# Second residual inside the convolution, routing scaled by rstd in the matmul, and a folded maximum of k

### What does this kernel compute?

```python
x = x + attention(_gn(x))     # rmsnorm; qkv; softmax(q) over channels of a head, softmax(k) over pixels
                              # with 4 memory columns; context; w_out, bias; rmsnorm
x = x + condconv(_gn(x))

# condconv, for each image b
pooled = mean of each 8x8 cell -> 128 x 4 x 4
y = relu(rconv_w @ pooled + rconv_b)                   # 16 x 16 values
gate = sigmoid(relu(fc_w @ y + fc_b))                  # 3 experts x 128 input channels
w[b] = sum over k of gate[k] * expert_weight[k]        # 128 x 128 x 3 x 3
out[b] = conv3x3(x[b], w[b], padding 1)
```

### Which lines change?

- The convolution's centre tap gets a one added on its diagonal (`filters_centre`), so the products carry the image itself. The image in the convolution has the group mean taken off; ScalarE adds it back as a bias (`gmean2`) when it copies each half from PSUM (`results`, one step later in the numbering). VectorE's `residual2` is gone.
- `routing_products` multiplies the centred cell means, ahead of `rstd` on GpSimd, and `rstd`, broadcast over 128 columns, takes the place of the matrix of ones in the routing matmul. Two convolution products move in front of this matmul.
- The maximum of k over tiles is taken by three pairwise maxima. The maximum over pixels is combined with that of the memory as one column, which is broadcast as the stationary operand against the identity.
- The unrolled part has two steps more, and the loop two steps less.

```diff
-        FIRST, LAST = OLDEST + 2, B - 2
+        FIRST, LAST = OLDEST + 4, B - 2
...
-            def pooled_normalise(b, p):
...
-                nc.gpsimd.tensor_tensor(pooled_n[:, :], pooled_c[:, :], rstd[(p + GAP) % 2][:, 1:2].to_broadcast((128, SP * SP)), ALU.mult).then_inc(pooled_n_done, 1)
...
                 nc.gpsimd.tensor_tensor(route_prod[:, :, :],
                                         rconv_t[:, :].unsqueeze(2).to_broadcast((128, RC, SP * SP)),
-                                        pooled_n[:, :].unsqueeze(1).to_broadcast((128, RC, SP * SP)),
+                                        pooled_c[:, :].unsqueeze(1).to_broadcast((128, RC, SP * SP)),
                                         ALU.mult).then_inc(route_prod_done, 1)
...
             def step(t, p):
+                do(routing_products, t, p, 4)
                 turn(inverse_deviations, t, p, 1)
-                do(pooled_normalise, t, p, 4)
-                do(routing_products, t, p, 4)
...
+            def results(b, p, h):
...
+                act.wait_ge(gmean2_done, b + 1)
+                act.wait_ge(conv_ps, 2 * b + h + 1)
+                if past(b, 2):
+                    act.wait_ge(stored[p], slot_count(b - 2, p))
+                nc.scalar.activation(result[p][:, half(h)], ps_conv[h][:, :], ACT.Identity, bias=gmean2[p][:, :]).then_inc(result_done, 1)
...
                 do(qkv_evacuate, t, p, 2, 4)
                 do(qkv_evacuate, t, p, 2, 5)
+                do(results, t, p, 5, 0)
                 do(qkv_evacuate, t, p, 2, 6)
                 do(qkv_evacuate, t, p, 2, 7)
                 do(filters_high, t, p, 4)
                 do(q_exponent, t, p, 2)
                 do(memk_exponent, t, p, 2)
                 do(k_exponent, t, p, 2)
+                do(results, t, p, 5, 1)
...
-                v.tensor_reduce(k_max_part[:, :], qkv[:, :, HID:2 * HID].rearrange("p t c -> p c t"), AX.X, ALU.max).then_inc(k_part_done, 1)
+                v.tensor_tensor(k_half[:, :, :], k[:, 0:NT // 2, :], k[:, NT // 2:NT, :], ALU.max).then_inc(k_half_done, 1)
+                v.tensor_tensor(k_quarter[:, :, :], k_half[:, 0:NT // 4, :], k_half[:, NT // 4:NT // 2, :], ALU.max).then_inc(k_quarter_done, 1)
+                v.tensor_tensor(k_max_part[:, :], k_quarter[:, 0, :], k_quarter[:, 1, :], ALU.max).then_inc(k_part_done, 1)
...
-                v.scalar_tensor_tensor(k_diag[:, :], ident[:, :], k_max[:, :], memk_diag[:, :], ALU.mult, ALU.max).then_inc(k_diag_done, 1)
+                v.tensor_tensor(k_max_all[:, :], k_max[:, :], memk_max[:, :], ALU.max).then_inc(k_max_all_done, 1)
...
+            def filters_centre(b, p):
+                dve.wait_ge(w_taps_done, b + 1)
+                centre = w_full[:, CO * (TAPS // 2):CO * (TAPS // 2 + 1)]
+                v.tensor_tensor(centre, centre, ident[:, :], ALU.add).then_inc(w_full_done, 1)
+
+            def gn2_mean(b, p):
...
+                v.tensor_scalar(gmean2[p][:, :], nmean[(p + GAP) % 2][:, 1:2], -1.0, None, ALU.mult).then_inc(gmean2_done, 1)
...
-            def residual2(b, p, h):
...
-                v.tensor_tensor(result[p][:, half(h)], ps_conv[h][:, :], x2[p][:, half(h)], ALU.add).then_inc(result_done, 1)
...
-                mm(ps_att[:, 0:HID], ones_r[:, :], k_diag[:, :], start=True, stop=True).then_inc(k_shift_ps, 1)
+                mm(ps_att[:, 0:HID], k_max_all[:, :].to_broadcast((128, 128)), ident[:, :], start=True, stop=True).then_inc(k_shift_ps, 1)
...
-                mm(ps_stat[:, 0:RF], ones[:, :], route_prod[:, :, :].rearrange("p r s -> p (r s)"),
+                mm(ps_stat[:, 0:RF], rstd[(p + GAP) % 2][:, 1:2].to_broadcast((128, 128)), route_prod[:, :, :].rearrange("p r s -> p (r s)"),
...
                 do(outputs, t, p, 2)
+                conv(2)
                 do(routing, t, p, 3)
-                conv(4)
+                conv(2)
```

More of the change, by code:

```diff
@@ L77, in attention_condconv_kernel @@
         zeros = sb("zeros", [128, H])
-        ones_r = sb("ones_r", [128, 128], F32R)
         group_avg = sb("group_avg", [128, 128])
@@ L93, in attention_condconv_kernel @@
         memk_max = sb("memk_max", [128, 1])
-        memk_diag = sb("memk_diag", [128, 128])
         memk_t = sb("memk_t", [MEM, HID])
@@ L107, in attention_condconv_kernel @@
         nmean = [sb(f"nmean{p}", [128, 2]) for p in range(2)]
+        gmean2 = [sb(f"gmean2_{p}", [128, 1]) for p in range(2)]
         dev = sb("dev", [128, 2])
@@ L126, in attention_condconv_kernel @@
         k_max = sb("k_max", [128, 1])
-        k_diag = sb("k_diag", [128, 128], F32R)
+        k_max_all = sb("k_max_all", [128, 1])
+        k_half = sb("k_half", [128, NT // 2, HID])
+        k_quarter = sb("k_quarter", [128, NT // 4, HID])
         k_exp = sb("k_exp", [128, NT, HID])
@@ L149, in attention_condconv_kernel @@
         pooled_c = sb("pooled_c", [128, SP * SP])
-        pooled_n = sb("pooled_n", [128, SP * SP])
         route_prod = sb("route_prod", [128, RC, SP * SP])
@@ L160, in attention_condconv_kernel @@
         gate_n = sb("gate_n", [128, K])
-        w_first = sb("w_first", [128, TAPS * CO])
         w_second = sb("w_second", [128, TAPS * CO])
@@ L173, in attention_condconv_kernel @@
         right_lo = [sb(f"right_lo{p}", [128, H, W], F32R) for p in range(2)]
-        result = [expert_raw[:, :, :].rearrange("o k f -> o (k f)")[:, N * p:N * p + N] for p in range(2)]
+        spare = expert_raw[:, :, :].rearrange("o k f -> o (k f)")
+        result = [spare[:, N * p:N * p + N] for p in range(2)]
+        w_first = spare[:, 2 * N:2 * N + TAPS * CO]
         ps_conv = [psum(f"ps_conv{h}", [128, 512]) for h in range(2)]
@@ L228, in attention_condconv_kernel @@
         k_max_done = sem("k_max_done")
-        k_diag_done = sem("k_diag_done")
+        k_max_all_done = sem("k_max_all_done")
+        k_half_done = sem("k_half_done")
+        k_quarter_done = sem("k_quarter_done")
         k_shift_ps = sem("k_shift_ps")
@@ L261, in attention_condconv_kernel @@
         pooled_c_done = sem("pooled_c_done")
-        pooled_n_done = sem("pooled_n_done")
         route_prod_done = sem("route_prod_done")
@@ L275, in attention_condconv_kernel @@
         w_full_done = sem("w_full_done")
+        w_taps_done = sem("w_taps_done")
+        gmean2_done = sem("gmean2_done")
         w_hi_done = sem("w_hi_done")
@@ L317, in run_steps @@
                 step(i + 1, 1 - FIRST % 2)
-            for t in range(LAST, STEPS):
+            for t in range(LAST, STEPS + 1):
                 step(t, t % 2)
@@ L443, in inverse_deviations @@
                     pool.wait_ge(gate_n_done, j - 1 - GAP)
+                    pool.wait_ge(route_y_ps, j - 1 - GAP)
                 c = columns(j)
@@ L484, in rms2, with routing_products @@
                 nc.gpsimd.tensor_tensor(scale2[:, :], ssq2[:, :], minus_half[:, :], ALU.pow).then_inc(scale2_done, 1)
-            def pooled_normalise(b, p):
+            def routing_products(b, p):
                 if not past(b, 1):
@@ L489, in pooled_normalise @@
                 pool.wait_ge(pooled_c_done, b + 1)
-                pool.wait_ge(rstd_done, b + GAP + 1)
-                nc.gpsimd.tensor_tensor(pooled_n[:, :], pooled_c[:, :], rstd[(p + GAP) % 2][:, 1:2].to_broadcast((128, SP * SP)), ALU.mult).then_inc(pooled_n_done, 1)
-            def routing_products(b, p):
-                pool.wait_ge(pooled_n_done, b + 1)
                 if past(b, 1):
@@ L534, in _ @@
         def _(act):
-            act.wait_ge(pool_zeros, 1)
-            nc.scalar.activation(ones_r[:, :], ones[:, :], ACT.Copy).then_inc(setup_act, 1)
             act.wait_ge(setup_dve, 1)
@@ L622, in filters_first @@
                     act.wait_ge(w_second_done, b)
-                nc.scalar.activation(w_first[:, :], experts[:, 0, :], ACT.Copy, scale=gate_n[:, 0:1]).then_inc(w_first_done, 1)
+                nc.scalar.activation(w_first, experts[:, 0, :], ACT.Copy, scale=gate_n[:, 0:1]).then_inc(w_first_done, 1)
             def filters_high(b, p):
@@ L629, in filters_high @@
                 nc.scalar.activation(w_hi[p][:, :, :].rearrange("p t o -> p (t o)"), w_full[:, :], ACT.Copy).then_inc(w_hi_done, 1)
+            def results(b, p, h):
+                if not past(b, 1):
+                    act.wait_ge(expert_tiles, EXPERT_FILLS)
+                act.wait_ge(gmean2_done, b + 1)
[3 more added lines that the diff above has]
+                nc.scalar.activation(result[p][:, half(h)], ps_conv[h][:, :], ACT.Identity, bias=gmean2[p][:, :]).then_inc(result_done, 1)
             def experts_evacuate():
@@ L678, in constants @@
                 v.tensor_copy(rconv_t[:, :], ps_y[:, 512:512 + RC]).then_inc(setup_dve, 1)
-                dve.wait_ge(setup_act, 2)
+                dve.wait_ge(setup_act, 1)
                 v.tensor_tensor(wqkv_lo[:, :], wqkv_t[:, :], wqkv_hi[:, :].bitcast(F32), ALU.subtract).then_inc(setup_dve, 1)
@@ L688, in constants @@
                 dve.wait_ge(setup_dve, 3)
```

(62 more changed lines are left out.)

### Where does the old version spend its time?

How to read it: one execution, slowest core, us unless ns; L and a number is a source line. 1 busy time by engine, 2 the same in 40 slices (tenths; PEclk the granted TensorE clock), 3 DMA queues, 4 the chain that set the end, 5 groups by cost and what they waited for, 6 DMA issues and landing times.

```text
span 488.7 us, 8419 instructions
## 1 busy us (share of the span) xinstructions
PE 434.4 (89%) x2398; PEld 370.8 (76%) x2398; DVE 384.1 (79%) x754; ACT 276.9 (57%) x828; POOL 244.0 (50%) x244
## 2 busy tenths in 40 slices
PE   2649676899999999999999999999999999998786
PEld 1438565788888878888788888888888888877575
DVE  3461488989798979899898979898989888896631
ACT  2354648384857565766748484757575757643110
POOL 4403436565727365554556573827366665433240
PEclk9986969799999999999999999999999999999899
DMA  7202024241607070524334250707070513233511
GB/s 217 118 0 86 3 86 174 85 175 56 246 1 302 1 274 28 196 105 150 151 119 182 77 223 14 286 0 300 1 270 32 189 70 146 114 114 145 213 46 43
DMA packets 18779, 61.53 MB, mean 126 GB/s; under 512 B 2992, under 2 KB 4032, under 8 KB 18752
## 3 DMA queue, kind: packets, MB, share of 16 engines
q1 hardware_dynamic: 18752, 61.21, 33.2%
HBM read 19.29 MB, written 8.39 MB: 57 GB/s over the span
## 4 chain that ended last, share of the span: by engine, by line
PE 57%; issue 15%; DVE 13%; POOL 8%; ACT 5%; POOLq 1%; DMA 1%; DVEq 0%; ACTq 0%
PE ps_conv L1150 26%; PE ps_att L1088 7%; PE ps_qkv L1068 3%; PE ps_qkv L1070 3%; PE ps_qkv L1069 3%; POOL rstd L445 3%; PE ps_qkv L1104 3%; DVE k_diag L764 2%; PE ps_stat L1127 2%; DVE q_max L779 2%; ACT qkv L570 2%; PE ps_qkv L1055 2%; POOL route_prod L498 2%; POOL pooled_n L491 2%; PE ps_att L1086 1%
## 5 line engine op out<-in xcount | busy, mean ns | idle before, releaser
L570 ACT ACTIVATE qkv<-ps_qkv,scale 128x384 f32<-128x384 f32 x128 | 70.4, 583 | 27.6 <-PE ps_qkv L1070 24.6
L476 POOL TENSOR_TENSOR q_exp<-q_exp,q_rsum 128x1024 f32<-128x1024 f32 x16 | 30.6, 1914 | 88.3 <-DVE q_rsum L800 88.3
L508 POOL TENSOR_TENSOR w_lo<-w_full,w_hi 128x1152 fp32r<-128x1152 f32 x16 | 42.5, 2659 | 55.9 <-ACT w_hi L629 39.5
L582 ACT ACTIVATE q_exp<-q_exp 128x1024 f32<-128x1024 f32 x16 | 17.0, 1061 | 68.1 <-DVE q_exp L786 68.1
L1068 PE MATMUL ps_qkv<-wqkv_hi,x_hi 128*128 128x384 f32 x128 | 45.6, 356 | 5.3 <-ACT qkv L570 4.7
L594 ACT ACTIVATE q_t<-ps_qkv 128x512 f32<-128x512 f32 x32 | 19.1, 597 | 49.0 <-PE ps_qkv L1104 49.0
L1069 PE MATMUL ps_qkv<-wqkv_lo,x_hi 128*128 128x384 f32 x128 | 43.9, 343 | 0.0
L1070 PE MATMUL ps_qkv<-wqkv_hi,x_lo 128*128 128x384 f32 x128 | 43.9, 343 | 0.0
L1150 PE MATMUL ps_conv<-left_hi,w_lo 128*128 128x512 f32 (+1 forms) x96 | 41.3, 431 | 0.0
L1150 PE MATMUL ps_conv<-img_hi,w_hi 128*128 128x512 f32 x96 | 38.0, 396 | 3.7 <-POOL w_lo L508 3.7
L466 POOL TENSOR_TENSOR x_lo<-x,x_hi 128x1024 fp32r<-128x1024 f32 x16 | 38.0, 2375 | 6.3 <-ACT x_hi L559 6.3
(11 more groups left out here) (137 smaller groups left out, 1263.5 us busy)
## 6 DMA issues: line engine op xcount, KB each, us to landing
xa<-in_x_dram SPq DMA_DIRECT2D x16, 512.0 KB, 3.8
xb<-in_x_dram SPq DMA_DIRECT2D x16, 512.0 KB, 4.7
out_dram<-expert_raw SPq DMA_DIRECT2D x16, 512.0 KB, 2.9
left_hi<-img_hi SPq DMA_DIRECT2D x16, 511.5 KB, 2.9
right_hi<-img_hi SPq DMA_DIRECT2D x16, 511.5 KB, 3.7
left_lo<-img_lo SPq DMA_DIRECT2D x16, 511.5 KB, 4.3
right_lo<-img_lo SPq DMA_DIRECT2D x16, 511.5 KB, 4.9
expert_raw<-_conv_expert_weight_dram SPq DMA_DIRECT2D x1, 1728.0 KB, 9.2
```

What stands on the lines that cost most here:

```text
L476: nc.gpsimd.tensor_tensor(q_exp[:, :, :], q_exp[:, :, :], q_rsum[:, :].unsqueeze(2).to_broadcast((128, NT * HEADS, DH)), ALU.mult).then_in ...
L508: nc.gpsimd.tensor_tensor(w_lo[p][:, :, :].rearrange("p t o -> p (t o)"), w_full[:, :], w_hi[p][:, :, :].bitcast(F32).rearrange("p t o -> ...
L570: nc.scalar.activation(qkv[:, t, 0:QKV], ps_qkv[t % 2][:, 0:QKV], ACT.Copy, scale=scale1[:, t:t + 1]).then_inc(qkv_done, 1)
```

### What were the times without the change?

| what | value |
|---|---|
| time, median of 3 | 489.87 us (489.65 to 490.08) |
| profiled execution | 490.54 us, span 488.7 us |
| busy: PE, DVE, ACT, POOL | 434.4, 384.1, 276.9, 244.0 us |
| PE busy in 0 to 75 us, 100 to 400 us, 450 to 489 us | 45.97, 291.96, 28.49 us |
| PE's waits between 100 and 400 us: routing products, k's diagonal | 5.6 us in 9, 2.0 us in 9 |

### What was expected?

TensorE was taken to set the pace, with two short waits each step. Terms 7.5 + 3 + 2 + 1.5 - 1.5 gave 12.5 us less from 489.9, rounded to 12: 478 us, range 473.5 to 484.5.

### What happened to the run time?

The kernel now needs 2.2% less time.

The changed kernel took 479.5 us (median of 4 runs, 478.36 to 479.83), the kernel before 489.98 us beside it on the same chip. The ratio is 0.9781, with a 95% interval of 0.9762 to 0.9799: 2.2% faster, 10.5 us. The profiled span fell from 488.7 to 476.6 us, 12.1 us: the profiled execution of the changed kernel was the fastest of its four (478.36 us) and that of the kernel before was at the upper end of its own (490.54), so the traces differ by somewhat more than the medians. PE was busy for 431.0 us in place of 434.4; DVE fell from 384.1 to 368.5 and ACT rose from 276.9 to 292.8, as the copy-outs changed hands.

What follows compares the result with a forecast made beforehand.

Steps and rivals of the forecast that it cites:

- Routing: TensorE's wait at the routing matmul: products formed ahead of rstd, matmul about 1.1 us earlier; 7.5 of 8.5 us saved.
- Wait at k's shift: TensorE's wait for k's diagonal: fold 0.8 us shorter, one column some 0.6 us less; 3 of 3.8 us saved.
- Partial maximum while the pipeline fills: TensorE's three waits for k's partial maximum during filling: three shorter maxima replace one reduction; 2 of 8.7 us saved.
- The last steps: TensorE's wait for the low filters at the end: filters start a microsecond earlier twice over; 1.5 of 3.7 us saved.
- Copy-outs on ScalarE: ScalarE takes VectorE's copy-outs; the first sits between qkv copies that TensorE waits for; 1.5 us charged.
- the forecast's case for a slower kernel: ScalarE copy-outs delay last qkv copies and next x's high part 0.6 us each, routing products delay rstd; 493 us, slower 0.05.

Runs made afterwards that it cites:

- the second residual alone: Kernel before with `residual2` replaced by the centre tap, copy-outs on ScalarE and two more unrolled steps: 492.08 us beside 489.6, ratio 1.0038.
- the k part alone: Kernel before with k's maximum folded in three pairwise maxima and one column in place of the diagonal: 489.28 us beside 489.6, ratio 0.9994.

### Why was the prediction right in its sum and wrong in its terms?

478 us was forecast, 12.5 us less by its terms and rounded to 12, and 479.5 measured, 10.5 us less than before.

The main cause of the outcome is the routing chain on GpSimd. The routing products were formed behind `rstd`, and TensorE's routing matmul, with all that stands behind it, waited for them, 8.5 us in all. With the products formed ahead of `rstd`, and `rstd` given to the matmul as its stationary operand, that wait was 0.5 us in the changed kernel; with this edit alone put into the kernel before, without even the two convolution products that the change also moved, the kernel took 478.82 us beside 489.64, 2.2% less, which is as much as the whole change brings.

Point by point:

- Routing, 7.5 us of 8.5 forecast: right in mechanism; 8.0 us of wait went. The two convolution products moved in front of the matmul were taken for useful cover. Moved alone they took the routing wait from 8.5 to 4.3 us but brought only 1.8 us (487.82 us beside 489.64), since the wait at the matmul that spreads k's maximum, k's shift, grew from 3.8 to 6.1 us: they left the stretch in front of that wait, where they had been cover too. Beside the shorter chain they add nothing that was measured: with them this part alone took 481.64 us beside 489.6.
- Wait at k's shift, 3 us of 3.8 forecast, because a 128-wide diagonal becomes one column and the fold is shorter: this step failed. The wait grew to 5.0 us. Two things were wrong in it. First, the end of that chain is not set by the width of its operations. The diagonal already ended 0.15 us behind GpSimd's `w_lo` in 14 of 16 images, and the column ends 0.01 us behind it; it is one value wide and took a median of 1.25 us where the diagonal had taken 0.86. So the fold, 0.6 us shorter, and the narrower operation together gave about 1 us in all: with this part alone the wait was 2.8 us in place of 3.8, though the kernel was no faster. With one operand of the column in PSUM it took 0.16 us, the wait fell to 1.4 us and the kernel to 475.02 us beside 489.6, a ratio of 0.9693 in place of 0.9781. Second, the two convolution products that left this stretch were put at nothing here: with the routing part alone the wait was 5.9 us with them moved and 4.2 us without.
- Partial maximum while the pipeline fills, 2 us of 8.7 forecast: 1.3 us. The fold and the one-column maximum, put in alone, left the time as it was (489.28 us beside 489.6); in the trace the wait at the routing matmul grew, to 10.8 us from 8.5. That this is the whole reason is not shown.
- The last steps, 1.5 us of the 3.7 waited for the low filters: the wait grew to 5.3 us. The filters were to start a microsecond earlier without the second residual. That did not happen: behind the last routing matmul `w_lo` started after 10.0 us before and 9.6 in the changed kernel, but after 10.2 with the second residual alone and 9.2 with the routing part alone. The wait grew with the routing part too, to 5.2 us, and to 4.5 without the moved products: it grows where TensorE arrives earlier. From the last routing matmul to the end it is only 0.4 us less.
- Copy-outs on ScalarE, 1.5 us charged: the wait for the qkv copies grew from 4.7 to 5.4 us. Alone, this part cost 0.4% (492.08 us beside 489.6), with VectorE 11.7 us less busy; what waited longer was the routing matmul, 11.8 us, and not the copies, whose wait stayed at 4.7. So the forecast's case for a slower kernel, at 493 us, met about its time here, but not by the copies that it named.
- Not in the forecast: one wait ahead of the first group means, put down to issue, fell from 6.0 to 3.8 us (it is 3.8 too with the k part alone, and 6.0 with either of the others). The pair of routing matmuls, no longer behind a wait, spans 0.59 us in most steps where it spanned 0.70. Against it, k's shift is now two matmuls an image in place of one (32 and 16 in the traces), 8.3 us busy in place of 5.5; what this costs in time was not isolated.

So the sum held although its terms did not. That it held is in part luck: for routing 7.5 us were forecast and that part alone brought 10.8 (8.0 with the two products moved, with intervals that overlap), for the rest 5 us were forecast and it brought nothing that the medians show, as the whole change is no faster than its routing part. The two traces show the same. Of the 12.5 us forecast, the five waits named gave 5.8 (8.0 at routing and 1.3 at the partial maximum; 1.2, 1.6 and 0.7 lost at k's shift, the low filters and the qkv copies). TensorE's other waits gave 2.8 us more, 2.2 of them at the one put down to issue, and its busy time, in which a matmul behind a wait counts for longer, fell by 3.4: 12.0 us, where the spans of the two profiled executions differ by 12.1 and the medians by 10.5.

### What carries over to other kernels?

When TensorE waits at two places in each step, shorten the chain that sets the end of the wait; matmuls shifted from one wait to the other come back, in good part, as a longer wait at the second. Before an operation is sized by its width, look whether its end coincides with that of another engine's operation: a one-column operation of 1.25 us is a wait under another name. In this kernel it paid to keep one operand of such a short VectorE operation in PSUM, since GpSimd was at work on SBUF at the time.

### What did the runs show of the hardware?

A VectorE operation can be held until one of GpSimd's ends. The maximum of one column, with both inputs in SBUF, began while GpSimd's `w_lo` ran and ended 0.01 to 0.02 us behind it, in 14 of 16 images (a median of 1.25 us, and 0.16 us in all images with one input in PSUM). The Trainium skill, "SBUF — State Buffer", section "Who interferes with whom", says that a VectorE instruction with two SBUF inputs contends with a GpSimd instruction that reads SBUF, and that one with at most one SBUF input outside the two-port modes does not; the two runs agree with both halves.

GpSimd is held by VectorE as well. Two steps of the kernel before (timeline), one where `rstd` began first, and one where VectorE's `img_lo`, with two SBUF inputs, did:

```profile
204.49 0.70 POOL L445 TENSOR_TENSOR rstd<-gvar,minus_half 128x2 f32<-128x2 f32 x1 [1.23 <-DVE gvar L738]
...
204.66 1.28 DVE L878 SCALAR_TENSOR_TENSOR img_lo<-x,nmean,img_hi 128x1024 fp32r<-128x1024 f32 x1 [0.26 <-ACT img_hi L611]
...
205.33 0.69 POOL L491 TENSOR_TENSOR pooled_n<-pooled_c,rstd 128x16 f32<-128x16 f32 x1
...
230.44 1.29 DVE L878 SCALAR_TENSOR_TENSOR img_lo<-x,nmean,img_hi 128x1024 fp32r<-128x1024 f32 x1
230.60 1.69 POOL L445 TENSOR_TENSOR rstd<-gvar,minus_half 128x2 f32<-128x2 f32 x1 [1.44 <-DVE gvar L738]
...
232.43 0.22 POOL L491 TENSOR_TENSOR pooled_n<-pooled_c,rstd 128x16 f32<-128x16 f32 x1
```

In the second, `img_lo` ended at 231.73 and `rstd` 0.56 us later, which is its own length where nothing else runs (0.55 us at the least). In the first, `rstd` was let through, and the operation behind it was held instead: `pooled_n` ended 0.08 us behind `img_lo` and took 0.69 us in place of 0.22. So in each of these steps the chain to the routing products was held by `img_lo` at one place or the other. The reverse, `rstd` holding up `img_lo`, does not show: `img_lo` took 1.28 to 1.30 us in all 16 images, whether it began ahead of `rstd` or behind it. In the kernel before, `rstd` was long in the four images in which `img_lo` led it by 0.16 to 0.25 us, and not where it led by 0.03 us or less or came behind. The steps in the loop that end in a routing with a long `rstd` are 26.7 us long, the others 25.9. With the routing part alone, and the two convolution products left where they were, `rstd` still takes 1.6 us in every other step of the loop, but the steps there are all 25.4 to 25.7 us long: TensorE no longer waits for it by more than 0.05 us.

The three long steps that the changed kernel still has (26.4 us, in the loop) show a third pair, of which no run was made:

```profile
202.66 1.20 POOL L464 TENSOR_SCALAR x<-xa,rstd,shift 128x1024 f32<-128x1024 f32 x1
...
203.02 0.86 DVE L953 TENSOR_SCALAR gate_n<-gate,rstd 128x3 f32<-128x3 f32 x1
```

`gate_n`, three values wide, took 0.86 to 1.09 us in three images, those of the long steps, and 0.23 to 0.26 us in all others. Here it ended at 203.88, GpSimd's operation at 203.86. The low filters then begin 11.4 us behind the routing matmul in place of 10.6. It is argued from the trace, not shown by a run, that this is what these steps lose.
